# A recommendation tower on one core: a buffer for each id group, pair splits ahead of the first tile's evictions, and other work between a tile's last transposes and its dots

## The chip, the cores and the metric

The kernel runs on one core of a Trainium2 chip. The metric is the device time of one execution in microseconds (us), as a median of several runs. The engines are named as in the profile: PE (TensorE, matmuls; PEld its weight loads), DVE (VectorE), ACT (ScalarE), POOL (GpSimd), SP (SyncE, which only issues DMAs here). A queue name such as SPq stands for the DMA instructions that an engine issues.

## The reference

For 2048 samples, 26 embedding rows are looked up and put beside one dense vector; all pairs of the 27 vectors are multiplied; dense features and the 351 products go through a three-layer MLP.

```python
e = jnp.stack([tbl_0[ids[:, 0]], ..., tbl_25[ids[:, 25]]], axis=1)      # [2048, 26, 128]
combined = jnp.concatenate([dense[:, None, :], e], axis=1)               # [2048, 27, 128]
inter = jnp.einsum('bnd,bmd->bnm', combined, combined)[:, TRIU_I, TRIU_J]  # [2048, 351]
h = jnp.concatenate([dense, inter, dense], axis=1)                       # [2048, 607]
h = jnp.maximum(h @ W_top1 + b_top1, 0.0)                                # [2048, 512]
h = jnp.maximum(h @ W_top2 + b_top2, 0.0)                                # [2048, 256]
y = h @ W_top3                                                           # [2048, 1]
```

## The kernel before

The batch is cut into 16 tiles of 128 samples, two tiles (j = 0, 1) to a unit, so 8 units (u = 0 to 7; LAST is 7). Everything is float32; where a matmul needs it, an operand is split into a high and a low part.

The vectors come in two ways. 18 tables are **gathered**: POOL issues one indirect DMA for each table and tile (L435, 36 a unit, 288 in all) into `rows`, which has one place for each of a unit's two tiles. Four vectors make a bankful (g = 0 to 4, the last has three); a gather for the next unit waits until the transposes of this unit's bankful are done. PE transposes a bankful ("turn", L783) into PSUM, and ACT copies it to `E` (L599). The other 8 small tables stay in SBUF and are **looked up** by matmul ("look up", L769 and L770): DVE makes a one-hot matrix for each chunk of 125 table rows (L694; six tables have 8 chunks, the last two 10, 68 chunks a unit) into a ring `one_hot`, PE multiplies, ACT copies to `E` (L585). The ids of these 8 tables come spread over all partitions, in three groups a unit (tables 0 to 2, 3 to 5, 6 and 7), issued on SP by `load_ids` into `ids_spread` (L456).

With `E` filled, PE makes the products of each sample ("dots", L803) in two halves of a tile; ACT copies the first half to `prods` (L606), DVE the second (L726). SP stores a unit's `prods` to HBM (L489) and loads them back transposed as `pairs_t` (L385). ACT and DVE split them (`split_pairs`: `pairs_hi` L578, `pairs_lo` L717), and PE runs the MLP on them: four first-layer steps ("hidden" 0 to 3, L821 and L829), two second-layer steps ("hidden" 4 and 5, L845), and "scores" (L857). The MLP of unit u-1 thus runs in unit u. The last unit's own MLP runs by tiles at the end (`last_first_layer`, L869 and L879).

The order on PE is written out by hand in `tile_steps`. In unit u, PE looks up for unit u+1, transposes for unit u, and runs the MLP of unit u-1. Each engine walks the same list of steps and does its share, in order; semaphores join them. SP walks its own list: for each unit the third id group of the next unit, its dense rows, the first id group of the unit after it, then `move_unit` (stores, the second id group of the unit after next, loads of pairs):

```python
for u in range(LAST):
    load_ids((u + 1) * ID_GROUPS + 2)
    load_dense(u + 1)
    if u + 2 < UNITS:
        load_ids((u + 2) * ID_GROUPS)
    move_unit(u)
```

Of the kernel before, what the change touches and what calls it, by code (L numbers as in the profile page):

```python
# [60 lines left out]
H2_CHUNKS = HIDDEN2 // P  # L61
HIDDEN = H1_CHUNKS + H2_CHUNKS

ONE_HOT_RING = 20
ACC_BANKS = 4
STAGES_IN_E = 5
TABLES_IN_FLIGHT = 3
# [55 lines left out]
def tile_steps(u, j):  # L123

    if u == 0:
        yield from first_unit_steps(j)
    elif u == LAST:
        yield from last_unit_steps(j)
    elif j == 0:
        for g in range(BANKFULS):  # L130
            yield "look up", u + 1, g
            yield "turn", u, j, g
        yield "dots", u, j, 0
        yield "look up", u + 1, BANKFULS
        yield "dots", u, j, 1
    else:
        yield "look up", u + 1, BANKFULS + 1
        yield "turn", u, j, 0
        for g in range(1, 3):
            yield "hidden", u - 1, 2 * g - 2  # L140
            yield "hidden", u - 1, 2 * g - 1
            yield "turn", u, j, g
        for k in range(BANKFULS + 2, ONE_HOT_TABLES - 1):
            yield "look up", u + 1, k
        yield "turn", u, j, 3
        for i in range(H1_CHUNKS, HIDDEN):
            yield "hidden", u - 1, i
        yield "turn", u, j, 4
        yield "dots", u, j, 0
        yield "look up", u + 1, ONE_HOT_TABLES - 1  # L150
        yield "dots", u, j, 1
        yield "scores", u - 1


def last_unit_steps(j):

    u = LAST
    for g in range(BANKFULS):
        if j == 1 and g == BANKFULS - 1:
            yield "hidden", u - 1, H1_CHUNKS  # L160
        yield "turn", u, j, g
        if j == 1 and g < H1_CHUNKS:
            yield "hidden", u - 1, g
    yield "dots", u, j, 0
    if j == 1:
        yield "hidden", u - 1, H1_CHUNKS + 1
    yield "dots", u, j, 1
    if j == 1:
        yield "scores", u - 1


def last_mlp_steps():
# [38 lines left out]
def dlrm_tower(nc, dense, ids, one_hot_ids, tables, w1, w2, mlp_columns, out):  # L211
# [35 lines left out]
    with ctx:  # L247

        def sb(name, shape, dt=F32):
            return ctx.enter_context(nc.sbuf_tensor(name, shape, dt))  # L250
# [12 lines left out]
        table_lo = sb("table_lo", [P, total_chunks, DIM], F32R)  # L263
        row_number_i = sb("row_number_i", [P, len(chunk_kinds), max_chunks], I32)
        row_number = sb("row_number", [P, len(chunk_kinds), max_chunks])
        ids_spread = sb("ids_spread", [P, 2, PER_ID_GROUP, UNIT], I32)
        one_hot = sb("one_hot", [P, ONE_HOT_RING, UNIT], F32R)
        prods = sb("prods", [P, VECTORS, UNIT_GROUPS])
        dense_t = sb("dense_t", [P, 2, SAMPLES_PER_GROUP, TILES_PER_UNIT, GROUPS])
# [52 lines left out]
        hi_done = sem("hi_done")  # L322
        lo_done = sem("lo_done")
        row_number_done = sem("row_number_done")
        spread_landed = [sem(f"spread_landed{q}") for q in range(2)]
        one_hot_ready = sem("one_hot_ready")
        one_hot_used = sem("one_hot_used")
        mlp_done = sem("mlp_done")
# [118 lines left out]
        def _(sp):  # L447
            first_ids = TILES_PER_UNIT * FEATURES

            def load_ids(n):  # L450

                if n >= 2:
                    sp.wait_ge(one_hot_ready, made_for[n - 2])
                u, first = n // ID_GROUPS, n % ID_GROUPS * PER_ID_GROUP
                here = min(PER_ID_GROUP, ONE_HOT_TABLES - first)
                sp.dma_start(  # L456
                    ids_spread[:, n % 2, :here, :].rearrange("p k x -> p (k x)"),
                    one_hot_ids[u : u + 1, first * UNIT : (first + here) * UNIT].partition_broadcast(P),
                ).then_inc(spread_landed[n % 2], 16)

            def load_dense(u):

# [19 lines left out]
            def move_unit(u):  # L482

                for b in range(HALVES):
                    sp.wait_ge(dots_read[b], (u + 1) * TILES_PER_UNIT)
                if u >= 1:
                    sp.wait_ge(pairs_landed, u * LOADS)
                for s in range(SAMPLES_PER_GROUP):
                    sp.dma_start(products_store[:, :, s, :], prods[quadrant(s), :, :]).then_inc(prods_stored, 16)  # L489
                if u + 2 < UNITS:  # L490
                    load_ids((u + 2) * ID_GROUPS + 1)
                sp.wait_ge(prods_stored, (u + 1) * STORES)
                if u == 0:
                    sp.wait_ge(w1_ready, W1_READY)
                else:
                    sp.wait_ge(acc_read, ACC_USE["hidden", u - 1, H1_CHUNKS - 1] + 1)
                for part in range(PAIR_PARTS):
                    load_pairs(sp, part, slice(0, UNIT), pairs_landed)
# [20 lines left out]
            sp.dma_start(w2_sb[:], w2.rearrange("(c p) o -> p c o", p=P)).then_inc(weights_landed, 16)  # L519
            sp.dma_start(columns[:], mlp_columns).then_inc(weights_landed, 16)  # L520
            load_ids(4)

            for u in range(LAST):
                load_ids((u + 1) * ID_GROUPS + 2)
                load_dense(u + 1)
                if u + 2 < UNITS:
                    load_ids((u + 2) * ID_GROUPS)
                move_unit(u)
            for b in range(HALVES):
                sp.wait_ge(dots_done[b], LAST * TILES_PER_UNIT)  # L530
# [27 lines left out]
        def _(act):  # L558
# [82 lines left out]
            for u in range(UNITS):  # L641
                for j in range(TILES_PER_UNIT):
                    for kind, *x in tile_steps(u, j):
                        if kind == "look up":
                            lookup_out(*x)
                        elif kind == "turn":
                            if u >= 1 and j == 1 and x[2] == 0:
                                split_pairs(u - 1)
                            turn_out(*x)
                        elif kind == "dots":  # L650
                            if x[2] == 0:
                                dots_out(u, j)
                                if u == 0 and j == 0:
                                    split_w1()
                        elif kind == "hidden":
                            hidden_out((kind, *x), x[1], slice(0, UNIT))
                            if u == LAST and x[1] == HIDDEN - 1:
                                last_tile_out(act)
                                act.wait_ge(pairs_landed, LAST * LOADS)
                                store_last(act, 1, ACT_PART, last_stored[1])  # L660
                        else:
                            score_out((kind, *x), x[0] * TILES_PER_UNIT, TILES_PER_UNIT)
            for kind, *x in last_mlp_steps():
# [9 lines left out]
        def _(dve):  # L673
# [11 lines left out]
            def one_hots(u, k):  # L685

                r, kind = rows_of[k], chunk_kinds.index(chunks_of[k])
                n = u * ID_GROUPS + k // PER_ID_GROUP
                dve.wait_ge(spread_landed[n % 2], (n // 2 + 1) * 16)
                for c in range(chunks_of[k]):  # L690
                    i = first_hot[u, k] + c
                    if i >= ONE_HOT_RING:
                        dve.wait_ge(one_hot_used, i - ONE_HOT_RING + 1)
                    nc.vector.tensor_scalar(  # L694
                        one_hot[:r, i % ONE_HOT_RING, :], ids_spread[:r, n % 2, k % PER_ID_GROUP, :],
                        row_number[:r, kind, c : c + 1], None, ALU.is_equal,
                    ).then_inc(one_hot_ready, 1)

# [42 lines left out]
            for u in range(UNITS):  # L741
                for j in range(TILES_PER_UNIT):
                    for kind, *x in tile_steps(u, j):
                        if kind == "look up" and tuple(x) not in AFTER_DOTS.values():
                            one_hots(*x)
                        elif kind == "dots" and x[2] == 1:
# [2 lines left out]

                            if (u, j) in AFTER_DOTS:  # L750
                                one_hots(*AFTER_DOTS[u, j])
                            dots_out(u, j)
                            if u >= 1 and j == 0:
                                split_pairs(u - 1)

        @block.tensor
        def _(pe):
# [199 lines left out]
```

## Time and profile before

| what | value |
|---|---|
| median of 3 runs | 421.34 us (419.54 to 422.53) |
| the profiled execution, its time | 424.27 us |
| the profiled execution, its span | 422.5 us |
| mean granted TensorE clock | 0.947 of full speed |
| PE busy | 336.6 us |
| POOL busy | 278.9 us |
| DVE busy | 198.1 us |
| ACT busy | 167.9 us |

The span runs from the first to the last instruction; the profiled execution's time is 1.8 us longer. Matmuls are pipelined, so PE's busy time counts overlaps and is no measure of what it could do at best. Register, branch and DMA-issuing instructions don't count as busy, and neither does the gap between POOL's gathers.

### The profile page before, as it was taken

What the parts mean: (1) busy time and instruction counts of PE and PEld (TensorE: products, weight loads), DVE (VectorE), ACT (ScalarE), POOL (GpSimd) and SP (SyncE); (2) the same over time, 40 slices, a digit from 0 to 9 for tenths busy, and PEclk for the clock granted to TensorE, in tenths of its full rate; (3) what the DMA queues carried; (4) which work ended last, traced back from release to release, by engine and by line L of the source; (5) the groups of instructions that cost most, each with busy time, mean ns of one, the idle gap of its engine ahead of it and who ended that gap; (6) DMA issues with size and microseconds to landing.
All of it is one profiled execution on the core that took longest, in us unless ns stands there. A gap on an engine that the chain in (4) does not pass through costs nothing.

```text
span 422.5 us, 13976 instructions
## 1 busy us (share of the span) xinstructions
PE 336.6 (80%) x6088; PEld 309.2 (73%) x6088; DVE 198.1 (47%) x583; ACT 167.9 (40%) x322; POOL 278.9 (66%) x298
## 2 busy tenths in 40 slices
PE   0777498998889589868889688868889588867887
PEld 0766487897778578768779578758779577756887
DVE  1676659898605645158505646149415453001000
ACT  2253551254444235243444336243353234453422
POOL 6777777777777777777777777777577774730010
PEclk9988889999999899998999899998999799986999
DMA  6454563562324523273324523263314621245120
GB/s 167 166 181 176 183 195 95 129 173 66 105 54 113 163 54 106 53 186 90 108 53 115 162 53 101 59 172 104 97 44 96 181 55 43 58 105 129 30 42 15
DMA packets 47488, 45.13 MB, mean 107 GB/s; under 512 B 31916, under 2 KB 37763, under 8 KB 47428
## 3 DMA queue, kind: packets, MB, share of 16 engines
q1 hardware_dynamic: 37266, 25.11, 20.8%
q0 software_dynamic: 9312, 19.00, 17.4%
q8 instruction: 48, 0.79, 0.7%
q10 hardware_dynamic: 850, 0.15, 0.2%
q14 instruction: 12, 0.10, 0.1%
HBM read 38.24 MB, written 5.98 MB: 105 GB/s over the span
## 4 chain that ended last, share of the span: by engine, by line
PE 59%; DMA 19%; SPq 6%; DVE 5%; ACT 5%; issue 4%; ACTq 0%; DVEq 0%
PE acc L769 13%; PE dots L803 12%; PE acc L770 11%; PE acc L829 8%; DMA E<-table_in 7%; PE acc L845 7%; DMA ids_spread<-one_hot_ids_in 6%; SPq L489 6%; DMA late_stages<-table_in 4%; PE turned L783 4%; PE acc L821 2%; ACT E L585 2%; DVE one_hot L694 2%; DVE pairs_lo L717 2%; PE acc L879 1%
## 5 line engine op out<-in xcount | busy, mean ns | idle before, releaser
L435 POOL DMA_INDIRECT rows<-table_in,ids_all x288 | 276.5, 960 | 97.0 <-issue 81.1
L769 PE MATMUL acc<-one_hot,table_hi 125*128 125x256 f32 x544 | 152.6, 315 | 47.0 <-DVE one_hot L694 46.8
L694 DVE TENSOR_SCALAR one_hot<-ids_spread,row_number 125x256 fp32r<-125x256 int32 x544 | 169.7, 387 | 28.7 <-DMA ids_spread<-one_hot_ids_in 28.7
L769 PEld LDWEIGHTS acc<-one_hot,table_hi 125*128 125x128 f32 x544 | 113.7, 209 | 54.1 <-issue 36.8
L770 PE MATMUL acc<-one_hot,table_lo 125*128 125x256 f32 x544 | 144.2, 298 | 0.0
L770 PEld LDWEIGHTS acc<-one_hot,table_lo 125*128 125x128 f32 x544 | 114.0, 210 | 0.0
L585 ACT COPY E<-acc 128x128 f32<-128x128 f32 x128 | 41.0, 430 | 117.2 <-PE acc L770 117.2
L599 ACT COPY E<-turned 128x512 f32<-128x512 f32 (+1 forms) x80 | 84.6, 1087 | 0.8 <-PE turned L783 0.8
L803 PE MATMUL dots<-E 128*27 128x27 f32 x4096 | 54.7, 195 | 20.7 <-issue 9.7
L726 DVE COPY prods<-dots 128x432 f32<-128x432 f32 x16 | 9.7, 606 | 130.3 <-PE dots L803 130.3
L803 PEld LDWEIGHTS dots<-E 128*27 128x27 f32 x4096 | 45.2, 106 | 32.1 <-issue 18.7
L783 PE MATMUL turned<-identity,rows 128*128 128x128 f32 x304 | 47.9, 284 | 2.5 <-ACT E L599 2.5
L783 PEld LDWEIGHTS turned<-identity,rows 128*128 128x128 f32 x304 | 37.1, 148 | 4.1 <-issue 3.4
L829 PE MATMUL acc<-pairs_hi,w_pair_hi 117*128 117x256 f32 x84 | 28.9, 344 | 12.0 <-DVE pairs_lo L717 12.0
L845 PE MATMUL acc<-h,w_sb 128*128 128x256 f32 (+1 forms) x144 | 29.7, 358 | 0.0
L615 ACT ACTIVATE h<-acc,columns 128x256 f32<-128x256 f32 (+1 forms) x36 | 16.2, 450 | 32.2 <-PE acc L829 27.5
L829 PEld LDWEIGHTS acc<-pairs_hi,w_pair_hi 117*128 117x128 f32 x84 | 16.4, 195 | 15.5 <-DVE pairs_lo L717 14.9
L845 PEld LDWEIGHTS acc<-h,w_sb 128*128 128x128 f32 x144 | 24.5, 190 | 2.6
L829 PE MATMUL acc<-pairs_lo,w_pair_hi 117*128 117x256 f32 x84 | 24.1, 287 | 0.0
L829 PE MATMUL acc<-pairs_hi,w_pair_lo 117*128 117x256 f32 x84 | 24.0, 286 | 0.0
L606 ACT COPY prods<-dots 128x432 f32<-128x432 f32 x16 | 8.3, 519 | 33.9 <-PE dots L803 31.3
L393 POOL DMA_DIRECT2D products_scratch<-prods x1 | 1.0, 1007 | 29.9 <-DVE prods L726 29.9
(40 smaller groups left out, 155.3 us busy)
## 6 DMA issues: line engine op xcount, KB each, us to landing
ids_spread<-one_hot_ids_in SPq DMA_DIRECT2D x16, 384.0 KB
products_scratch<-prods SPq DMA_DIRECT2D x28, 182.2 KB
rows<-table_in,ids_all POOLq DMA_INDIRECT x288
E<-table_in SPq DMA_DIRECT2D x5, 500.0 KB
ids_spread<-one_hot_ids_in SPq DMA_DIRECT2D x8, 256.0 KB
pairs_t<-products_scratch SPq DMA_DIRECT2D x14, 117.0 KB
late_stages<-table_in SPq DMA_DIRECT2D x2, 625.0 KB
rows<-dense_in SPq DMA_DIRECT2D x8, 128.0 KB
```

Source lines behind the costliest of these rows:

```text
L435: pool.indirect_dma_start(out=rows[:, j, n, :], out_offset=None, in_=tables[f], in_offset=bass.IndirectOffsetOnAxis(ap=ids_all[:, col : co ...
L489: sp.dma_start(products_store[:, :, s, :], prods[quadrant(s), :, :]).then_inc(prods_stored, 16)
L585: last = nc.scalar.copy(e_slots(u % 2, j)[:, TRANSPOSED + k, :, :], bank[:, j * P : (j + 1) * P].rearrange("p (s g) -> p s g", g=GROUPS),)
L599: nc.scalar.copy(e_slots(u % 2, j)[:, n0 : n0 + n, :, :], src).then_inc(turned_read[bank], 1)
L615: last = nc.scalar.activation(h1[:, i, cols], src, ACT.Relu, bias=b1_sb[:, i : i + 1])
L694: nc.vector.tensor_scalar(one_hot[:r, i % ONE_HOT_RING, :], ids_spread[:r, n % 2, k % PER_ID_GROUP, :], row_number[:r, kind, c : c + 1], N ...
L769: nc.tensor.matmul(bank[:, :UNIT], table_hi[:r, c0 + c, :], hot, start=(c == 0), stop=False)
L770: nc.tensor.matmul(bank[:, :UNIT], table_lo[:r, c0 + c, :], hot, start=False, stop=(c == chunks_of[k] - 1)).then_inc(one_hot_used, 1)
L783: last = nc.tensor.transpose(turned[i % 2][:, n, :], rows[:, j, table, :], identity[:])
L803: last = nc.tensor.matmul(dots[half][s * QUADRANT : s * QUADRANT + VECTORS, x, :VECTORS], vectors, vectors, start=True, stop=True,)
L829: last = nc.tensor.matmul(bank, w[:PAIR_ROWS, c, outs], x[:PAIR_ROWS, c, :], start=False, stop=(c == PAIR_CHUNKS - 1 and x is pairs_lo),)
L845: last = nc.tensor.matmul(bank, w2_sb[:, c, outs], h1[:, c, cols], start=(c == 0), stop=(c == H1_CHUNKS - 1))
```

## The change

Three things are moved. First, `ids_spread` has three buffers in place of two, one for each id group, each with a semaphore; a load of a group waits for the one-hots of the same group one unit before, in place of those of the group two before. SP issues the first two groups of the unit after next together, right behind the dense rows, and the third behind the stores. The ring `one_hot` shrinks from 20 to 17 chunks. Second, the pair splits on ACT and DVE stand ahead of the first tile's evictions of dots (in the last unit on ACT ahead of the fourth bankful's). Third, in the first tile of a unit the last two turns stand together and the fifth look-up behind them; in the second tile a second-layer step stands between the last turn and the dots; in the last unit the MLP of unit 6 is spread over both tiles, and none of it is left between or behind the last dots.

```diff
-ONE_HOT_RING = 20
+ONE_HOT_RING = 17
...
     elif j == 0:
-        for g in range(BANKFULS):
+        for g in range(BANKFULS - 1):
             yield "look up", u + 1, g
             yield "turn", u, j, g
+        yield "turn", u, j, BANKFULS - 1
+        yield "look up", u + 1, BANKFULS - 1
         yield "dots", u, j, 0
         yield "look up", u + 1, BANKFULS
         yield "dots", u, j, 1
...
-        yield "turn", u, j, 3
-        for i in range(H1_CHUNKS, HIDDEN):
-            yield "hidden", u - 1, i
-        yield "turn", u, j, 4
+        for g in range(3, BANKFULS):
+            yield "turn", u, j, g
+            yield "hidden", u - 1, H1_CHUNKS + g - 3
         yield "dots", u, j, 0
...
 def last_unit_steps(j):
     u = LAST
-    for g in range(BANKFULS):
-        if j == 1 and g == BANKFULS - 1:
-            yield "hidden", u - 1, H1_CHUNKS
-        yield "turn", u, j, g
-        if j == 1 and g < H1_CHUNKS:
-            yield "hidden", u - 1, g
-    yield "dots", u, j, 0
-    if j == 1:
-        yield "hidden", u - 1, H1_CHUNKS + 1
-    yield "dots", u, j, 1
-    if j == 1:
-        yield "scores", u - 1
+    if j == 0:
+        for g in range(BANKFULS):
+            yield "turn", u, j, g
+            if g >= BANKFULS - 2:
+                yield "hidden", u - 1, g - (BANKFULS - 2)
+        yield "dots", u, j, 0
+        yield "hidden", u - 1, 2
+        yield "dots", u, j, 1
+    else:
+        for g in range(BANKFULS):
+            if g < 3:
+                yield "hidden", u - 1, g + 3
+            elif g == 3:
+                yield "scores", u - 1
+            yield "turn", u, j, g
+        yield "dots", u, j, 0
+        yield "dots", u, j, 1
...
-        ids_spread = sb("ids_spread", [P, 2, PER_ID_GROUP, UNIT], I32)
+        ids_spread = sb("ids_spread", [P, ID_GROUPS, PER_ID_GROUP, UNIT], I32)
...
-                if n >= 2:
-                    sp.wait_ge(one_hot_ready, made_for[n - 2])
+                if n >= ID_GROUPS:
+                    sp.wait_ge(one_hot_ready, made_for[n - ID_GROUPS])
...
                 if u + 2 < UNITS:
-                    load_ids((u + 2) * ID_GROUPS + 1)
+                    load_ids((u + 2) * ID_GROUPS + 2)
...
             load_ids(4)
+            load_ids(5)
             for u in range(LAST):
-                load_ids((u + 1) * ID_GROUPS + 2)
                 load_dense(u + 1)
                 if u + 2 < UNITS:
                     load_ids((u + 2) * ID_GROUPS)
+                    load_ids((u + 2) * ID_GROUPS + 1)
                 move_unit(u)
...
-                            if u >= 1 and j == 1 and x[2] == 0:
+                            if (u, j, x[2]) == (LAST, 0, BANKFULS - 2):
                                 split_pairs(u - 1)
                             turn_out(*x)
                         elif kind == "dots":
                             if x[2] == 0:
+                                if 1 <= u < LAST and j == 0:
+                                    split_pairs(u - 1)
                                 dots_out(u, j)
...
-                            dots_out(u, j)
                             if u >= 1 and j == 0:
                                 split_pairs(u - 1)
+                            dots_out(u, j)
```

On SP, one unit's DMAs in the steady part (`ids_spread` 128x768 is a first or second id group, 128x512 a third). Before:

```order
L466 DMA rows<-dense_in 128x2x128
L456 DMA ids_spread<-one_hot_ids_in 128x768
L489 DMA products_scratch<-prods 729x1x64 x4
L456 DMA ids_spread<-one_hot_ids_in 128x768
L385 DMA pairs_t<-products_scratch 117x1x256 x2
L385 DMA pairs_t<-products_scratch 104x1x256
L385 DMA pairs_t<-products_scratch 13x256
L456 DMA ids_spread<-one_hot_ids_in 128x512
```

And in the changed kernel, the same unit:

```order
L474 DMA rows<-dense_in 128x2x128
L464 DMA ids_spread<-one_hot_ids_in 128x768 x2
L497 DMA products_scratch<-prods 729x1x64 x4
L464 DMA ids_spread<-one_hot_ids_in 128x512
L392 DMA pairs_t<-products_scratch 117x1x256 x2
L392 DMA pairs_t<-products_scratch 104x1x256
L392 DMA pairs_t<-products_scratch 13x256
```

The second id group (the second 128x768 row) moved from behind the stores of a unit to ahead of them.

On ACT, the end of a unit's first tile and the start of its second (L599 is a bankful's copy, L585 a look-up's, L578 the split, L606 the first half of the dots). Before:

```order
L585 COPY E<-acc 128x4x32 x2
L599 COPY E<-turned 128x3x4x32
L606 COPY prods<-dots 128x27x16
L585 COPY E<-acc 128x4x32 x4
L578 CAST pairs_hi<-pairs_t 117x768
L598 COPY dense_t<-turned 128x4x32
```

And in the changed kernel:

```order
L608 COPY E<-turned 128x3x4x32
L594 COPY E<-acc 128x4x32 x2
L587 CAST pairs_hi<-pairs_t 117x768
L615 COPY prods<-dots 128x27x16
L594 COPY E<-acc 128x4x32 x4
L607 COPY dense_t<-turned 128x4x32
```

The split moved ahead of the copy of the dots, and a look-up's copy now follows the last bankful's.

On PE, the end of the last unit, from the second-layer steps of unit 6 to the first matmuls of the last MLP. Before:

```order
L845 MATMUL acc<-h,w_sb 128x256 x4
L783 MATMUL turned<-identity,rows 128x128 x3
L803 MATMUL dots<-E 27x27 x64
L845 MATMUL acc<-h,w_sb 128x256 x4
L803 MATMUL dots<-E 27x27 x64
L857 MATMUL acc<-columns,h_first 128x1
L857 MATMUL acc<-columns,h 128x1
L857 MATMUL acc<-columns,h_first 128x1
L857 MATMUL acc<-columns,h 128x1
L869 MATMUL acc<-dense_t,w_dense 128x128 x4
```

And in the changed kernel:

```order
L856 MATMUL acc<-h,w_sb 128x256 x4
L794 MATMUL turned<-identity,rows 128x128 x4
L868 MATMUL acc<-columns,h_first 128x1
L868 MATMUL acc<-columns,h 128x1
L868 MATMUL acc<-columns,h_first 128x1
L868 MATMUL acc<-columns,h 128x1
L794 MATMUL turned<-identity,rows 128x128 x7
L814 MATMUL dots<-E 27x27 x128
L880 MATMUL acc<-dense_t,w_dense 128x128 x4
```

Both second-layer steps and the scores moved ahead of the last two turns; both halves of the last dots stand in a row.

## Rows read from the trace of the kernel before

**Rows 1.** Waits: engine, line, released by: total us, times, longest us.

```profile
PE acc L769 <- DVE one_hot L694: 46.8, 15, 12.2
...
PE acc L829 <- DVE pairs_lo L717: 12.0, 7, 2.7
PE dots L803 <- issue: 9.7, 9, 1.7
PE dots L803 <- ACT E L599: 7.5, 7, 1.1
```

**Rows 2.** Timeline of SP, units 3 and 4: start us, us, instruction.

```profile
205.32 0.47 SPq L456 DMA_DIRECT2D ids_spread<-one_hot_ids_in  x1
225.90 4.19 SPq L489 DMA_DIRECT2D products_scratch<-prods  x4
230.13 1.49 SPq L456 DMA_DIRECT2D ids_spread<-one_hot_ids_in  x1
233.56 2.84 SPq L385 DMA_DIRECT2D pairs_t<-products_scratch  x4
```

**Rows 3.** Timeline of DVE in unit 4; in brackets idle before, releaser.

```profile
236.09 10.84 DVE L694 TENSOR_SCALAR one_hot<-ids_spread,row_number 125x256 fp32r<-125x256 int32 x34 [5.39 <-DMA ids_spread<-one_hot_ids_in]
```

**Rows 4.** Timeline of PE, first tiles of units 2, 3 and 6.

```profile
141.40 0.55 PE L769 MATMUL acc<-one_hot,table_hi 125*128 125x256 f32 x1 [4.54 <-DVE one_hot L694]
...
182.73 0.36 PE L769 MATMUL acc<-one_hot,table_hi 125*128 125x256 f32 x1
...
184.65 0.60 PE L783 MATMUL turned<-identity,rows 128*128 128x128 f32 x4
189.02 0.55 PE L769 MATMUL acc<-one_hot,table_hi 125*128 125x256 f32 x1 [3.77 <-DVE one_hot L694]
...
333.35 0.55 PE L769 MATMUL acc<-one_hot,table_hi 125*128 125x256 f32 x1 [4.44 <-DVE one_hot L694]
```

**Rows 5.** Busy time by engine in a stretch, granted clock third from the end.

```profile
189.00:192.40 3.40, 3.38 (x16) 3.40 (x17) 3.40 (x12) 0.00 (x0) 2.49 (x4) 0.52 0.63 205
```

**Rows 6.** Waits of POOL.

```profile
POOL rows L435 <- issue: 81.1, 266, 0.3
...
POOL rows L435 <- PE turned L783: 14.6, 21, 3.4
```

**Rows 7.** Timeline of POOL: the 234th gather, the longest wait, the last gather.

```profile
298.70 0.94 POOL L435 DMA_INDIRECT rows<-table_in,ids_all  x1 [0.31 <-issue]
...
351.23 0.94 POOL L435 DMA_INDIRECT rows<-table_in,ids_all  x1 [3.45 <-PE turned L783]
...
373.96 0.94 POOL L435 DMA_INDIRECT rows<-table_in,ids_all  x1 [0.30 <-issue]
```

**Rows 8.** DMA issues of the page: the last number is us from issue to landing.

```profile
pairs_t<-products_scratch POOLq DMA_DIRECT2D x1, 6.5 KB, 2.9
```

**Rows 9.** Timeline of PE, last turn of unit 6's first tile.

```profile
340.24 0.49 PE L783 MATMUL turned<-identity,rows 128*128 128x128 f32 x3
```

**Rows 10.** The chain that ended last, from 369 us on: start us, us, what.

```profile
370.99 0.62 DVE prods L726
...
381.84 2.74 DMA pairs_t<-products_scratch
...
386.55 2.06 PE acc L829 x9
...
397.05 0.33 PE turned L783 x3
...
398.46 1.26 PE dots L803 x78
399.72 1.92 PE acc L845 x8
...
403.47 0.62 DVE prods L726
...
414.63 2.68 PE acc L879 x24
```

More of the change, by code:

```diff
@@ L324, in dlrm_tower @@
         row_number_done = sem("row_number_done")
-        spread_landed = [sem(f"spread_landed{q}") for q in range(2)]
+        spread_landed = [sem(f"spread_landed{q}") for q in range(ID_GROUPS)]
         one_hot_ready = sem("one_hot_ready")
@@ L450, in load_ids @@
             def load_ids(n):
-                if n >= 2:
-                    sp.wait_ge(one_hot_ready, made_for[n - 2])
-                u, first = n // ID_GROUPS, n % ID_GROUPS * PER_ID_GROUP
+                if n >= ID_GROUPS:
+                    sp.wait_ge(one_hot_ready, made_for[n - ID_GROUPS])
+                u, group = n // ID_GROUPS, n % ID_GROUPS
+                first = group * PER_ID_GROUP
                 here = min(PER_ID_GROUP, ONE_HOT_TABLES - first)
                 sp.dma_start(
-                    ids_spread[:, n % 2, :here, :].rearrange("p k x -> p (k x)"),
+                    ids_spread[:, group, :here, :].rearrange("p k x -> p (k x)"),
                     one_hot_ids[u : u + 1, first * UNIT : (first + here) * UNIT].partition_broadcast(P),
-                ).then_inc(spread_landed[n % 2], 16)
+                ).then_inc(spread_landed[group], 16)
             def load_dense(u):
@@ L654, in _ @@
                                     split_w1()
-                        elif kind == "hidden":
-                            hidden_out((kind, *x), x[1], slice(0, UNIT))
-                            if u == LAST and x[1] == HIDDEN - 1:
+                            elif (u, j) == (LAST, 1):
                                 last_tile_out(act)
@@ L660, in _ @@
                                 store_last(act, 1, ACT_PART, last_stored[1])
+                        elif kind == "hidden":
+                            hidden_out((kind, *x), x[1], slice(0, UNIT))
                         else:
@@ L687, in one_hots @@
                 r, kind = rows_of[k], chunk_kinds.index(chunks_of[k])
-                n = u * ID_GROUPS + k // PER_ID_GROUP
-                dve.wait_ge(spread_landed[n % 2], (n // 2 + 1) * 16)
+                group = k // PER_ID_GROUP
+                dve.wait_ge(spread_landed[group], (u + 1) * 16)
                 for c in range(chunks_of[k]):
@@ L694, in one_hots @@
                     nc.vector.tensor_scalar(
-                        one_hot[:r, i % ONE_HOT_RING, :], ids_spread[:r, n % 2, k % PER_ID_GROUP, :],
+                        one_hot[:r, i % ONE_HOT_RING, :], ids_spread[:r, group, k % PER_ID_GROUP, :],
                         row_number[:r, kind, c : c + 1], None, ALU.is_equal,
```

## Prediction

> **What bounds the kernel now.** I read four views in this order: the table of waits, the timeline of PE through one unit, the timelines of what PE waits for, and then POOL's, because a gain on PE is worth only what the next engine lets through.
>
> The waits show one large entry on PE in the steady part: look-ups that wait for one-hots, 46.8 us in 15 waits [rows 1]. Part of that is the start of the kernel (the longest, 12.2, is the very first look-up), where nothing changes. The rest has a pattern: in the first tile of units 2 to 6, at the fourth look-up, PE stands still for 3.8 to 4.5 us (three of the five stand in [rows 4]). Five times a mean of 4.2 is 21 us. What it waits for is seen on DVE, which itself sat idle 5.4 us until ids landed [rows 3], and on SP: that id group was issued at 230.13, behind four stores that began at 225.90 and that had to wait for the unit's last dots [rows 2]. The transfer takes 5.9 us from there to DVE's start at 236.09. The wait costs more than itself. A look-up of 8 chunks normally takes 1.9 us (182.73 to 184.65, where the turn begins); the one after the wait takes 3.4, at a granted clock of 0.52 [rows 4, 5], that is at TensorE's lower level of 1.2 GHz. That adds 1.5 us each time, 7.5 in all.
>
> Three smaller waits come once in each of units 1 to 6: both tiles' dots wait about 1.1 us for the copy of the last bankful (under "ACT E" for the first tile, under "issue" for the second), and the first hidden step waits 1.55 for the low part of the pairs (12.0 less the last unit's 2.7, over six) [rows 1]. Together 3.7 us a unit, 22 in all.
>
> **POOL is nearly a bound as well.** Its gathers follow each other with a fixed gap of 0.30 us 266 times; it waited for PE only 21 times, 14.6 us together [rows 6], the worst late in the run [rows 7]. Take the ordinary gap off those waits (21 x 0.30 = 6.3) and 8.3 us are left that a faster PE could give back. The last gather, issued at 373.96 [rows 7], can thus start at 365.7 at the earliest: 288 gathers at this pace take that long whatever PE does.
>
> **The change, part by part.** *Id groups.* The second group is now issued where the first was, at the place of the 205.32 row, some 25 us earlier [rows 2]. The one-hots whose buffer it overwrites were made by then: the old load at that place waited for the same ones. DVE's wait should go whole, with PE's 21 us and the 7.5 of low clock. In the old place stands the third group, with 256 KB in place of 384 and needed only after six more look-ups. What is late next on DVE: it makes a chunk in 0.32 us (10.84 / 34, [rows 3]), 8 in 2.55, and PE uses 8 and a turn in 2.27. DVE enters a unit one look-up ahead, and I find it still ahead at the fifth look-up by about 1 us. The smaller ring takes a lead of at most 17 chunks away from 20, more than that head start needs; I cost it at nothing. If DVE did pace PE, it would cost 0.3 a look-up, 1.5 a unit.
>
> *Turns, look-up, dots.* Between the first tile's last turn and its dots there is now 1.9 us of look-up, while ACT copies two bankfuls; between the second tile's, 1.9 us of a second-layer step (the L845 row, [rows 10]). Both exceed the 1.1 us wait. I take both waits as gone but for 0.1 or so.
>
> *Pair splits.* Done before the dots' copies they are ready some 5 us before the first hidden step, and 1.55 goes. ACT and DVE, being in order, may now stand waiting for the pairs with copies queued behind; that is a rival, below.
>
> *The last unit.* The trip from the end of unit 6's dots through HBM to the first hidden step took 15.6 us (370.99 to 386.55, [rows 10]), and PE filled part of it with dots of unit 7's first tile. In the new order those come behind hidden 0 and 1, so after the trip: two halves at 1.3 to 1.9 us, +3.6 at that point. In exchange, hidden 5 (1.92, at 399.72) no longer stands between the last dots' halves.
>
> **The sum.** On PE alone, relief ahead of unit 7 is 21 + 7.5 + 22 = 50 us. POOL doesn't let that through. The last turn of unit 6's first tile stood at 340.24 [rows 9]; less 21 + 7.5 + 5 x 3.7 it would come at 293. Its last gather, the 234th, is issued at 298.70 [rows 7] and lands later. For a gather's landing no row exists, since nothing waited for one; the nearest is POOL's other load, 2.9 us from issue [rows 8]. The ends are 0.94, the instruction itself, and 5.9, an id group's [rows 2, 3]. I take 2.9, the same queue. So that turn waits until 301.6, 8 us for its rows, and from about unit 5 on the gathers set the pace. The last gather lands at 365.7 + 2.9 = 368.6.
>
> The Trainium skill ("DMA: Bandwidth & Descriptors", section "Anatomy of one DMA — SWDGE (gpsimd) path") puts a DMA issued by POOL at 2.0 us plus its bytes over 436 GB/s; a gather of 64 KB would by that estimate land after 2.15 us, and the sum would be 0.75 lower. No run here shows it yet.
>
> Can PE be ready at 368.6? From 301.6, the rest of unit 6 took 30.75 before (340.24 to 370.99); less 3.7 of waits, plus the 1.9 of look-up that now follows the turn, plus about 2 us for the second tile's last rows (18 gathers take 22.5 us, PE's way there about 20.5): dots end at 332.5. Add the trip of 15.6: the first hidden step at 348. From there to the last turn PE took 10.5 before (386.55 to 397.05); now also 3.6 of dots, 1.9 of hidden 5, two turns of 0.35 and the scores, which I estimate at 1: 17.7, so 365.8. That is 3 us ahead of the gathers; the gathers end last, but not by much. From the last turn to the end of the dots it was 6.4 (397.05 to 403.47), less hidden 5's 1.9 is 4.5; from there to the end of the span 19.0, the last tile's trip and its MLP, unchanged. Span: 368.6 + 4.5 + 19.0 = 392.1. PE sits idle for most of 3 us before that last turn, so I add half of the 1.5 that a low clock cost: 392.9. Plus 1.8 outside the span: 394.7, against 424.27 in the profiled execution; the median of the runs lies 2.9 below that execution, so **391.8 us**.
>
> **The rivals.** (a) *PE's own chain ends last.* After waits for rows in units 5 to 7 and the idle 15.6 us before the first hidden step, PE could stay at 1.2 GHz through the last unit. For it: the low clock behind each wait [rows 5], and the first nine hidden matmuls at 2.06 us [rows 10]. Against it: in rows 5 the clock was back within one look-up. If most of the 17.7 us ran at half speed (dots less so), the last turn would come 5 to 9 us later than 368.6, and the time would be 397 to 401. The Trainium skill ("TensorE: Matmul & The Clock Gate", section "HAM oscillation — how this bites in real kernels") says that a kernel whose TensorE waits for data between bursts starts every burst at the low rate; by that rule each wait for rows is paid again, and this trace agrees with the 1.5 us behind each wait for ids. (b) *The change doesn't do what it says*, because the second id group still lands late. Against it: 25 us of lead for a transfer of 6. Then only the 22 goes: dots of unit 6 end at 349, hidden 0 at 364.6, the last turn at 382, the time is 404. (c) *Slower:* ACT stands at the split until the pairs land. Before, they landed 13.9 us after the dots' end (233.56 + 2.84 + 2.74 is 239.1; the dots ended at 225.2, which is the stores' start less DVE's 0.62, [rows 2, 10]); PE now reaches the end of the next dots' first half after 14.1 and the first hidden step after 20.5, and the two splits need 1.8. So it decides from a landing 18.7 us after the dots; past that, each us costs six. To pass 421 the pairs would have to land some 11 us later than they do. Nothing moved onto that path; one group on it is smaller.
>
> **How the numbers follow.** Forecast (gathers end last) 0.77, time 388 to 397; (a) 0.13, 397 to 401; (b) 0.05, 404; (c) 0.03, over 421; no effect that a measurement can tell, for a reason I don't see, 0.02. A measurement of this kernel can tell about 1%, 4 us. The low end takes off the clock's 0.75, the shortest landing (2.0) and the spread of the runs (1.8): 387. The high end takes in (a): 402. Faster by over 1%: the forecast, (a) and (b), 0.95; same 0.02; slower 0.03.
>
> **What would show it.** In the changed kernel's profile DVE waits for ids no more in the steady part, and the fourth look-up follows the third turn at once. POOL's waits for PE fall from 14.6 us to about its ordinary gaps, and its last gather is issued near 365.7. PE has a new wait, for `rows`, at the first tile's last turns of units 5 and 6 (8 us in unit 6) and at the last turns of unit 7. The dots' and the pairs' small waits are gone in units 1 to 6, while the first hidden step of unit 7 waits longer than 2.7 us. I am wrong if POOL waits for PE anywhere by more than a us or two, or if the last turn follows the scores without a wait.

## The result and the profile after

The change takes 396.83 us, median of 4 runs (395.02 to 398.31), against 420.95 for the kernel before (4 runs on the same chip): ratio 0.9424, 95% interval 0.9365 to 0.9483, 24 us faster. The forecast was 391.8, so the time came out 5.0 us later, inside the range. The profiled execution took 398.31 us, its span is 396.5 and its mean granted clock 0.931.

The waits of the changed kernel (engine, line, released by: total us, times, longest us), PE's and POOL's, answer to [rows 1, 6]:

```profile
PE turned L794 <- DMA rows<-table_in,ids_all: 24.6, 12, 4.2
PE acc L780 <- DVE one_hot L705: 23.9, 10, 12.1
PE acc L840 <- DVE pairs_lo L728: 4.4, 1, 4.4
PE dots L814 <- issue: 2.6, 2, 1.6
...
POOL rows L442 <- issue: 87.2, 286, 0.3
...
POOL rows L442 <- PE turned L794: 0.3, 1, 0.3
```

PE's ten waits for one-hots all lie in the first 69 us; the five waits of 4 us in units 2 to 6 are gone. So are the dots' and the pairs' small waits but for those of the last unit. In their place stands a wait that the kernel before did not have, 24.6 us for gathered rows. POOL no longer waits for PE (14.6 us in 21 waits before, [rows 6]); one gather follows the other to the end.

The timeline of SP in the unit of [rows 2], then DVE's wait of [rows 3] one unit on:

```profile
184.03 1.25 SPq L464 DMA_DIRECT2D ids_spread<-one_hot_ids_in  x2
201.31 4.60 SPq L497 DMA_DIRECT2D products_scratch<-prods  x4
206.31 0.88 SPq L464 DMA_DIRECT2D ids_spread<-one_hot_ids_in  x1
```

```profile
232.58 2.12 DVE L705 TENSOR_SCALAR one_hot<-ids_spread,row_number 125x256 fp32r<-125x256 int32 x7 [4.37 <-DMA ids_spread<-one_hot_ids_in]
```

Two groups are issued together, 17 us ahead of the stores. The DVE row is from unit 4, whose pair of groups SP issued at 227.44. DVE still waits for ids once in each of five units (3.9 to 4.7 us), now for the pair of groups. But at that point it has run ahead of PE, and no look-up waits for it. An idle time of 5.4 us on DVE cost PE 4 us a unit before; one of 4.4 costs it nothing now.

The timeline of PE, its waits from unit 4 on (start us, us, instructions; in brackets idle before, releaser), answers to [rows 4, 9]:

```profile
214.75 0.55 PE L794 MATMUL turned<-identity,rows 128*128 128x128 f32 x3 [2.98 <-DMA rows<-table_in,ids_all]
...
305.12 0.90 PE L794 MATMUL turned<-identity,rows 128*128 128x128 f32 x3 [3.20 <-DMA rows<-table_in,ids_all]
...
341.25 1.11 PE L794 MATMUL turned<-identity,rows 128*128 128x128 f32 x4 [4.19 <-DMA rows<-table_in,ids_all]
345.37 1.11 PE L794 MATMUL turned<-identity,rows 128*128 128x128 f32 x4 [3.01 <-DMA rows<-table_in,ids_all]
351.70 0.58 PE L840 MATMUL acc<-pairs_hi,w_pair_hi 117*128 117x256 f32 x1 [4.36 <-DVE pairs_lo L728]
...
363.50 0.60 PE L794 MATMUL turned<-identity,rows 128*128 128x128 f32 x4
...
371.80 0.55 PE L794 MATMUL turned<-identity,rows 128*128 128x128 f32 x3 [1.56 <-DMA rows<-table_in,ids_all]
```

The waits for rows begin in unit 4. In the last unit they stand next to the trip of the pairs, so the two hide each other in part. After the two waits of 341.25 and 345.37 a turn of four takes 1.11 us, at a granted clock of 0.50; after the shorter waits of units 4 to 6 (0.7 to 1.4 us) it takes 0.66, at 1.00. The stretches of the last unit (length, busy time of PE, PEld, DVE, ACT, POOL with counts, granted clock, DMA share, GB/s) show it too:

```profile
335.00:351.00 16.00, 5.14 (x42) 3.74 (x30) 0.92 (x2) 4.66 (x7) 12.04 (x14) 0.61 0.59 155
351.00:372.00 21.00, 18.22 (x343) 16.15 (x344) 1.25 (x2) 9.21 (x15) 14.45 (x16) 0.89 0.36 84
372.00:378.50 6.50, 3.91 (x263) 3.54 (x262) 0.35 (x1) 1.37 (x2) 0.00 (x0) 0.74 0.07 19
```

PE is busy for 5.1 of 16 us and is granted 0.61 of its 2.4 GHz on average, much of it the lower level of 1.2; then it is busy again and the clock is back at 0.89.

The chain that ended last (start us, us, what) answers to [rows 10]:

```profile
367.83 0.94 POOL rows L442
...
369.08 2.67 DMA rows<-table_in,ids_all
...
371.80 0.55 PE turned L794 x3
372.34 0.99 issue
373.33 2.32 PE dots L814 x134
375.64 1.60 issue
377.25 0.88 PE dots L814 x58
...
378.15 0.62 DVE prods L737
```

Back from the last dots it runs through the landing of the last gather into POOL, gather after gather, as far back as the view follows it (356 us). Before, it ran through the trip of unit 6's pairs.

### The profile page after: what moved, and what is told of

Same layout as the page of the kernel before. It is cut to its first block and busy times, and to the rows that moved or that the text cites. A ratio compares the mean times of both kernels' runs of the same rounds, so it can differ in the third digit from the quotient of the medians.

```text
span 396.5 us, 13976 instructions
## 1 busy us (share of the span) xinstructions
PE 333.8 (84%) x6088; PEld 307.0 (77%) x6088; DVE 200.0 (50%) x583; ACT 170.9 (43%) x322; POOL 282.0 (71%) x298
## 5 line engine op out<-in xcount | busy, mean ns | idle before, releaser
L442 POOL DMA_INDIRECT rows<-table_in,ids_all x288 | 279.6, 971 | 89.0 <-issue 87.2
L705 DVE TENSOR_SCALAR one_hot<-ids_spread,row_number 125x256 fp32r<-125x256 int32 x544 | 172.1, 389 | 66.2 <-PE acc L781 43.7
L780 PE MATMUL acc<-one_hot,table_hi 125*128 125x256 f32 x544 | 149.1, 310 | 24.0 <-DVE one_hot L705 23.9
L781 PE MATMUL acc<-one_hot,table_lo 125*128 125x256 f32 x544 | 141.3, 294 | 0.0
L780 PEld LDWEIGHTS acc<-one_hot,table_hi 125*128 125x128 f32 x544 | 110.4, 203 | 29.3 <-DVE table_lo L690 13.2
L781 PEld LDWEIGHTS acc<-one_hot,table_lo 125*128 125x128 f32 x544 | 110.9, 204 | 0.0
L794 PE MATMUL turned<-identity,rows 128*128 128x128 f32 x304 | 49.0, 289 | 24.8 <-DMA rows<-table_in,ids_all 24.6
L814 PEld LDWEIGHTS dots<-E 128*27 128x27 f32 x4096 | 46.6, 109 | 17.0 <-issue 11.9
L832 PE MATMUL acc<-dense_t,w_dense 128*128 128x256 f32 x56 | 17.8, 401 | 0.0
L840 PEld LDWEIGHTS acc<-pairs_hi,w_pair_lo 117*128 117x128 f32 x84 | 16.4, 196 | 0.8
```

Of the source, the lines that this page charges most:

```text
L442: pool.indirect_dma_start(out=rows[:, j, n, :], out_offset=None, in_=tables[f], in_offset=bass.IndirectOffsetOnAxis(ap=ids_all[:, col : co ...
L705: nc.vector.tensor_scalar(one_hot[:r, i % ONE_HOT_RING, :], ids_spread[:r, group, k % PER_ID_GROUP, :], row_number[:r, kind, c : c + 1], N ...
L780: nc.tensor.matmul(bank[:, :UNIT], table_hi[:r, c0 + c, :], hot, start=(c == 0), stop=False)
L781: nc.tensor.matmul(bank[:, :UNIT], table_lo[:r, c0 + c, :], hot, start=False, stop=(c == chunks_of[k] - 1)).then_inc(one_hot_used, 1)
L794: last = nc.tensor.transpose(turned[i % 2][:, n, :], rows[:, j, table, :], identity[:])
L814: last = nc.tensor.matmul(dots[half][s * QUADRANT : s * QUADRANT + VECTORS, x, :VECTORS], vectors, vectors, start=True, stop=True,)
```

## Experiments

Each ratio is to runs of the kernel before beside it on the same chip, with its 95% interval. Theory: the gathers end last, one after the other, and set the time; the rivals say what else might.

**Which part gives the time.** First the kernel before with the id buffers alone:

```diff
-ONE_HOT_RING = 20
+ONE_HOT_RING = 17
...
-        ids_spread = sb("ids_spread", [P, 2, PER_ID_GROUP, UNIT], I32)
+        ids_spread = sb("ids_spread", [P, ID_GROUPS, PER_ID_GROUP, UNIT], I32)
...
-                if n >= 2:
-                    sp.wait_ge(one_hot_ready, made_for[n - 2])
+                if n >= ID_GROUPS:
+                    sp.wait_ge(one_hot_ready, made_for[n - ID_GROUPS])
```

(with SP's order of loads as in the change.)

> The kernel before with the id buffers alone: three buffers, the second group issued early, the ring of 17; splits and order as before. Theory (the gathers end last): PE loses only the 28.5 us of the one-hot wait and its low clock, so the small waits stay (1.1, 1.1 and 1.55 us a unit), but most of them hide in PE's waits for rows. Unit 6's dots end near 342, the pairs are ready near 358, the last turn would come near 368 and its rows land near 371: time 395 to 400, within 1% of the changed kernel. Rival (each small wait on PE counts): the 22 us stay on the path, time 413 to 419.

Measured: 400.01 us, ratio 0.9454 (0.9400 to 0.9508); the profiled execution took 396.05, its span is 394.2. The last gather is issued there at 366.36.

Then the change without the id buffers: order and splits as in the change, the lines above as before.

```diff
-ONE_HOT_RING = 17
+ONE_HOT_RING = 20
...
-        ids_spread = sb("ids_spread", [P, ID_GROUPS, PER_ID_GROUP, UNIT], I32)
+        ids_spread = sb("ids_spread", [P, 2, PER_ID_GROUP, UNIT], I32)
```

> The changed kernel with the id buffers undone: two buffers and the old issue order, ring of 20; splits and order of the change stay. Theory: PE saves only the small waits, 22 us by unit 7, the fourth look-up still waits about 4 us in units 2 to 6; dots of unit 6 end near 349, the last turn near 382, ahead of it no wait for rows: time 402 to 408. Rival (the gathers set the end whatever PE does): about 396.

Measured: 407.48 us, ratio 0.9589 (0.9526 to 0.9651). Its waits of PE, and the timeline of PE at two places:

```profile
PE acc L778 <- DVE one_hot L703: 45.7, 15, 12.1
PE acc L838 <- DVE pairs_lo L726: 10.5, 1, 10.5
```

```profile
271.05 0.55 PE L778 MATMUL acc<-one_hot,table_hi 125*128 125x256 f32 x1 [4.50 <-DVE one_hot L703]
...
363.79 0.58 PE L838 MATMUL acc<-pairs_hi,w_pair_hi 117*128 117x256 f32 x1 [10.54 <-DVE pairs_lo L726]
```

The waits for one-hots are all there. PE ends last here: the last gather is issued at 366.26, its rows are waited for by nobody, and the trip of unit 6's pairs lies bare for 10.5 us. So each half of the change helps alone (5.5% and 4.1%), but together they give about as much as the id buffers alone. To see how much the rest adds, both ran once more on one chip.

```diff
(the kernel before with the id buffers alone, as above)
```

> The kernel before with the id buffers alone, a second time, beside a third run of the whole change on the same chip. Theory (the gathers set the pace, the order and the splits only turn one wait into another): the last gather is issued between 365 and 369 us as in the change, and the two times differ by less than 1% (4 us). Rival (the order and the splits still save what they were forecast to save behind the last gather, chiefly the second-layer step of 2.0 us that stood between the halves of the last dots): this kernel is 2 to 4 us slower than the change, with the difference behind the last gather and not ahead of it.

```diff
(the change, nothing edited)
```

> The whole change once more, for the comparison with the id buffers alone on one chip. Theory: within 4 us of the id buffers alone, last gather near 369 us, last turn to the end of the dots 6 to 7 us against about 6.2 with the id buffers alone (there a second-layer step stands between the halves). Rival: 2 to 4 us faster than the id buffers alone.

Measured: id buffers alone 398.33 us, ratio 0.9427 (0.9378 to 0.9476); the change 397.46, ratio 0.9385 (0.9345 to 0.9425). The difference is 0.9 us by the medians and 1.8 by the ratios, below what the intervals can tell: no gain is shown, and the lower end of the rival's 2 to 4 us is not excluded. The waits of PE with the id buffers alone:

```profile
PE dots L805 <- issue: 9.8, 9, 1.3
PE acc L831 <- DVE pairs_lo L719: 9.3, 6, 1.6
PE dots L805 <- ACT E L601: 7.5, 7, 1.1
PE turned L785 <- DMA rows<-table_in,ids_all: 6.5, 4, 2.9
```

27 us of small waits stay (the first three rows), most of which the whole change removes. There, 24.6 us of waits for rows stand instead of 6.5. The order and the splits changed what PE waits for, and the rows come no sooner. They even come later: in the profiles of this pair the last gather is issued at 366.82 with the id buffers alone and at 369.16 in the change, because more of the change's gathers are long (below, "The long gathers": 7.5 us in all against 5.0). From the start of the last turn to the end of the span the change takes 25.7 us against 27.0. In these two executions, then, the order gains 1.3 us behind the gathers and loses more than that ahead of them. The end of the kernel with the id buffers alone, the last gather on POOL and then PE:

```profile
366.82 0.94 POOL L435 DMA_INDIRECT rows<-table_in,ids_all  x1 [0.30 <-issue]
```

```profile
369.41 0.49 PE L785 MATMUL turned<-identity,rows 128*128 128x128 f32 x3
370.99 1.26 PE L805 MATMUL dots<-E 128*27 128x27 f32 x128 [1.08 <-issue]
372.18 1.99 PE L847 MATMUL acc<-h,w_sb 128*128 128x256 f32 x8
374.10 1.60 PE L805 MATMUL dots<-E 128*27 128x27 f32 x128
```

PE comes to the last turn 2.6 us after the last gather's issue and needn't wait for it: both bounds meet there. From that turn to the end of the dots it takes 6.3 us with a second-layer step of 2.0 between the halves; the change without that step takes 6.35 (371.80 to 378.15 in the chain above). Why follows below.

**The last unit's order.** The change, with the last unit's steps and splits as before (the function's old body, [rows 9, 10] show its end):

```diff
 def last_unit_steps(j):
     u = LAST
+    for g in range(BANKFULS):
+        if j == 1 and g == BANKFULS - 1:
+            yield "hidden", u - 1, H1_CHUNKS
+        yield "turn", u, j, g
+        if j == 1 and g < H1_CHUNKS:
+            yield "hidden", u - 1, g
...
```

> The changed kernel with the last unit's order of before (the first tile's dots ahead of the pairs, hidden 5 between the last dots' halves). Theory: the last turn waits for its rows at the same time, near 371 us, with more room on PE (the first tile's dots are done early); behind it hidden 5 stands between the halves again, +1.9 us, but the 1.6 us gap between the halves goes: time within 2 us of the changed kernel. Rival (PE's own chain ends last): the 3.6 us of dots no longer behind the pairs come off the end, time 392 to 394.

Measured: 399.22 us, ratio 0.9410 (0.9352 to 0.9468), against 0.9424 (0.9365 to 0.9483) for the change in its own runs. No difference can be told. PE waits 27.8 us for rows, and the last gather is issued at 367.43. The last turn comes at 371.69, but not after a wait as expected: PE waits for the fourth bankful's rows (2.05 us, until 366.22) and its own steps fill the time from there. The chain runs through that bankful's last gather, and the order of the last unit is worth nothing that these runs can tell.

**Fewer gathers.** The theory's direct test is to take gathers out, first 60, later 12 (of 288), with the change on that chip beside the latter.

```diff
+            all_of = [n for n in bankful(g) if n > 0]
+            return all_of[:-1] if u >= 2 and g in (0, 1, 2, 3, 4) else all_of
```

> The changed kernel with 60 of the 288 gathers left out (the last of each bankful in units 2 to 7; the rows of an earlier unit stay in their place, so a part of the look-up is not computed). Theory (the gathers end last): POOL ends some 75 us earlier, no turn waits for rows, and PE's own chain shows: unit 6's dots end near 321, the pairs near 337, the last turn near 355, span 377 to 382, about 16 below the changed kernel's 396.5. Rival (PE's chain, low clock and trips in the last unit, end last anyway): span 392 or more.

Measured: 373.57 us (2 runs), ratio 0.8813 (0.8751 to 0.8874), span 370.5, below the 377 to 382 expected. No turn waits for rows. POOL waits for PE again (11.2 us in 12 waits).

```diff
+            return all_of[:-1] if u >= 2 and g in (2,) else all_of
```

> The changed kernel with 12 of the 288 gathers left out (the last of the third bankful of each tile in units 2 to 7; an earlier unit's row stays in its place). Theory (the gathers end last): 12 gathers at 1.25 us are 15 us; the last lands near 356, PE's own chain in the last unit ends between 350 and 356, so the time falls by 13 to 15 us. Rival (PE's chain through the last unit ends within 2 us of the gathers and does not move with them): it falls by 2 us at most.

```diff
(the change, nothing edited)
```

> The changed kernel once more, beside the three that follow. Ratio to before 0.94 to 0.95; last gather issued between 366 and 370 us, depending on how many gathers are stretched; a gap of 1.6 to 2.3 us inside the last tile's dots, which stand in one row on PE.

Measured: 382.38 us with 12 fewer, ratio 0.9014 (0.8978 to 0.9050); the change 397.08, ratio 0.9351 (0.9314 to 0.9388). That is 14.7 us for 12 gathers, 1.22 each, against 1.24 for an instruction and its gap (0.94 + 0.30, [rows 7]). The end of the kernel with 12 fewer on POOL, then on PE:

```profile
351.00 0.94 POOL L443 DMA_INDIRECT rows<-table_in,ids_all  x1 [0.30 <-issue]
```

```profile
336.20 0.58 PE L841 MATMUL acc<-pairs_hi,w_pair_hi 117*128 117x256 f32 x1 [5.33 <-DVE pairs_lo L729]
...
354.51 1.26 PE L795 MATMUL turned<-identity,rows 128*128 128x128 f32 x7
357.06 2.16 PE L815 MATMUL dots<-E 128*27 128x27 f32 x178 [1.28 <-ACT E L609]
360.98 0.94 PE L815 MATMUL dots<-E 128*27 128x27 f32 x78 [1.76 <-issue]
```

The last seven transposes run without a wait: at this point PE's own chain ends last, by the trip of unit 6's pairs. The theory holds for the change and stops holding at about 12 gathers fewer. Sixty fewer gave 23 us (by the two ratios on their chips, 0.8813 and 0.9351), far from 60 x 1.24, for the same reason.

**The halves of the last dots.** Behind the last turn the change takes 1.8 us more than forecast. A gap stands inside the dots (1.60 us in the chain). This edit fills it with the scores:

```diff
-            elif g == 3:
-                yield "scores", u - 1
             yield "turn", u, j, g
         yield "dots", u, j, 0
+        yield "scores", u - 1
         yield "dots", u, j, 1
```

> The changed kernel with the scores of unit 6 moved from ahead of the last two turns to between the halves of the last dots. Theory (PE runs out of instructions when 128 small dots matmuls stand in a row, as no semaphore explains the gap): the gap of 1.6 to 2.3 us goes, 0.9 of scores stands there instead, time 0.5 to 1.5 us below the changed kernel of the same call. Rival (the gap is a wait for ACT or DVE, which copy the first half): it stays behind the scores, time 0 to 1 us above.

Measured: 397.34 us, ratio 0.9347 (0.9304 to 0.9390), the change beside it 0.9351. The forecast gain of 0.5 to 1.5 is missed. The timeline of PE:

```profile
372.45 0.55 PE L793 MATMUL turned<-identity,rows 128*128 128x128 f32 x3 [0.66 <-DMA rows<-table_in,ids_all]
373.98 1.75 PE L813 MATMUL dots<-E 128*27 128x27 f32 x128 [0.99 <-issue]
375.67 0.59 PE L867 MATMUL acc<-columns,h_first 128*128 128x1 f32 x2
...
377.47 2.02 PE L813 MATMUL dots<-E 128*27 128x27 f32 x128
```

The gap is gone, but the scores take its place for 1.8 us and the second half takes 2.02, both at a granted clock of 0.50. From the last turn to the dots' end it is 7.0 us here, 6.35 in the change, where the clock was 0.50 up to the gap and 1.00 behind it. So to fill the gap with work was worth nothing: the dots' end comes no sooner. The rival, a wait for the copies on ACT or DVE, isn't borne out either: the time, 0.3 us above, lies in its range, but no gap stands behind the scores. It also fails on the place of the gap. In the seven profiles that have the two halves in a row at the end, the gap stands with 78 of the 256 matmul records left, inside the second half, where the code has no semaphore wait.

**The long gathers.** POOL was busy 282.0 us after and 278.9 before, with the same instructions. Gathers that begin while DVE subtracts two tensors take longer. One of them in the change, on POOL and on DVE:

```profile
263.48 0.94 POOL L442 DMA_INDIRECT rows<-table_in,ids_all  x1 [0.30 <-issue]
264.73 1.49 POOL L442 DMA_INDIRECT rows<-table_in,ids_all  x1 [0.30 <-issue]
```

```profile
264.46 0.94 DVE L728 TENSOR_TENSOR pairs_lo<-pairs_t,pairs_hi 117x768 fp32r<-117x768 f32 x1
```

DVE still had 0.67 us to go when the gather began, and the gather took 0.55 longer than its neighbour. The edit makes both subtractions (of tables and of pairs) instructions with one input:

```diff
-                nc.vector.tensor_tensor(
-                    pairs_lo[:PAIR_ROWS], pairs_t[:PAIR_ROWS], pairs_hi[:PAIR_ROWS].bitcast(F32), ALU.subtract
-                ).then_inc(pairs_ready, 1)
+                nc.vector.tensor_scalar(pairs_lo[:PAIR_ROWS], pairs_t[:PAIR_ROWS], 0.0, None, ALU.mult).then_inc(pairs_ready, 1)
```

> The changed kernel with the subtractions of table_lo and pairs_lo on DVE replaced by a multiplication of the one input by zero, so the low parts are not computed. Theory (a gather on POOL is stretched while DVE runs an operation with two inputs in SBUF): the gathers above 1 us, 18 of them in the changed kernel, fall to a few, POOL's busy time to 272 to 274, the last gather is issued at 361 to 363, and since the gathers set the end the time falls by 4 to 7 us. Rival (the stretch comes from DMA traffic): as many long gathers, same time.

Measured: 393.97 us, ratio 0.9289 (0.9249 to 0.9329), the change beside it 0.9351 (0.9314 to 0.9388). The medians differ by 3.1 us and the intervals just touch. The last gather, and the gather beside the pairs' instruction with the latter's row:

```profile
261.65 1.28 POOL L442 DMA_INDIRECT rows<-table_in,ids_all  x1 [0.30 <-issue]
...
364.86 0.94 POOL L442 DMA_INDIRECT rows<-table_in,ids_all  x1 [0.30 <-issue]
```

```profile
261.56 0.55 DVE L728 TENSOR_SCALAR pairs_lo<-pairs_t 117x768 fp32r<-117x768 f32 x1
```

The last gather is issued 3.9 us earlier than in the change beside it (368.74), and the time by which gathers exceed 0.944 us, summed over those above 0.97, falls from 7.4 to 3.5. The two agree. The sizes fall short of what was expected: 3.1 us and not 4 to 7, the last gather at 364.86 and not at 361 to 363, and 15 gathers above 1 us where "a few" were expected (the first profile of the change has 15 too, not 18).

The rows show why. In the first profile of the change 13 gathers begin inside a subtraction and are lengthened, and each is longer by the time that DVE still had to go, less 0.12 to 0.13 us. That leaves no part to DMA traffic. But beside the one-input form the same holds for the six gathers that begin inside it (0.34 us longer for 0.46 left at 261.65). Six more, which had begun 0.2 to 0.5 us ahead of such an instruction, are longer by 0.08 to 0.35; none that had begun ahead of a subtraction is longer by more than 0.05. So it isn't that a gather goes free beside one input: the instruction is shorter, 0.55 us against 0.94. That two inputs are the condition, as the theory had it, is not borne out.

By the Trainium skill ("SBUF — State Buffer", section "Who interferes with whom") a VectorE instruction with two inputs in SBUF contends with a GpSimd instruction that reads SBUF, and the second to issue is blocked until the first is done. By that rule the gather at 264.73 would be 0.67 us longer; it was 0.55, so the trace agrees in kind and nearly in size.

## Why the prediction was right or wrong

**The bound.** That POOL would be the bound with PE relieved, that it would no longer wait for PE, and that the time would follow the last gather: all shown, by the chain and by 14.7 us for 12 gathers.

**Id groups.** PE's 21 us of waits went, as said. The sign "DVE waits for ids no more" was wrong: DVE waits as often and nearly as long, but ahead of need. With the id buffers alone the sign holds (1.4 us in three waits), so it is the rest of the change that brings DVE to this point ahead of its ids. That the step gives the whole gain by itself, as far as these runs can tell, was not said.

**Turns, look-up, dots, pair splits.** The waits went as said. That they are worth little beside the id buffers follows from the sum, which had relief of 50 us on PE and let 30 through; the runs show 0.9 us by the medians, not told from nothing.

**Waits for rows.** In unit 6 they come to 4.6 us (1.39 and 3.20), not 8, and they begin in unit 4, not 5. The first hidden step of unit 7 comes at 351.7 (348 forecast) after a wait of 4.4. The last turn waits 1.56 in place of 2.8 (2.30 and 2.46 in the two repeats). PE thus had less in hand than I said, and rival (a) was nearer than its 0.13 told: PE would have been ready at 370.2, not 365.8 (unit 6's dots end 2.6 us later than forecast, the trip of the pairs takes 1.0 more, the steps behind it 0.8). But the clock in the last unit was back at 0.89 after 351 us, and (a) needed it low to the end. Rivals (b) and (c) did not happen: the ids came early, and no copy on ACT held PE up.

**The sum.** The step that failed is "288 gathers at this pace take that long whatever PE does": the last gather was issued at 369.08, not 365.7. Of these 3.4 us, 3.1 are longer gathers, by the same sum as above (7.7 in the change, 4.7 before). I had carried over the pace of the kernel before as if DVE's subtractions couldn't touch it; the run with one-input instructions shows that they do. Beside the pairs' subtraction stand 2.3 of the 3.1 (five of its seven instructions lengthen a gather, two before); 0.9 stand beside the tables' subtractions in the first 53 us, where the change moves little. Why more gathers fall on them in the change was not tested.

The second is "less hidden 5's 1.9 is 4.5" for the last turn to the end of the dots: it took 6.35. I added 0.8 for a low clock there and took the halves at full speed. Two halves in a row hold a gap inside the second, which the kernel before showed too. There, in unit 7's first tile:

```profile
380.57 1.60 PE L803 MATMUL dots<-E 128*27 128x27 f32 x114 [1.70 <-issue]
```

This is the longest wait of the row "PE dots <- issue" in [rows 1]; I read that row as a mean and did not look where its longest stood. Taking hidden 5 away from between the halves brought the gap in its place, and nothing of the 1.9 us was won. The low clock, for which I had added, isn't what cost it: from the first of these dots to the restart behind the gap it is 3.9 us in the change, at 0.50 up to the gap, and 3.9 with 12 gathers fewer, at 1.00.

The other terms: the landing took 2.67 us, not 2.9, and the tail from the end of the dots 18.35, not 19.0. Against the forecast span of 392.9, the last turn came 3.2 later (371.80 against 368.6), the dots took 1.85 more, the tail 0.65 less, and the 0.8 that I had added for the clock was part of the dots: +3.6, which is 396.5. The other 1.4 us lie between execution and median: the median lies 1.5 below the profiled execution, and I took 2.9 from the runs before.

The Trainium skill's estimate ("DMA: Bandwidth & Descriptors", section "Anatomy of one DMA — SWDGE (gpsimd) path") of 2.15 us for a gather is 0.5 short of the 2.67 in the chain, which runs from issue to PE's start.

## What to carry to other kernels

When a wait is removed, ask which resource works back to back behind it, and count its work to the end: here 288 gathers at 1.24 us were the floor, and the order and the splits could do little more than trade one wait for another. Before an edit that moves work from between two steps, look up how those two steps run when they stand in a row in the same trace. The pace of an engine taken from one trace holds only if what runs beside it stays the same; the few longest rows of a group, set beside what the other engines do at that time, show what lengthens it.

## What the runs showed of the hardware

- An indirect DMA on POOL that begins while DVE subtracts two tensors in SBUF is lengthened until shortly before that instruction's end: by the time left less 0.12 to 0.13 us, in all 13 cases of the change (1.49 us where 0.67 was left, 0.94 for its neighbours). This sums to 7.3 of the 7.7 us. A one-input instruction lengthens it by the same rule (six cases, up to 1.31), and also when it starts 0.2 to 0.5 us behind the gather.
- Where two halves of dots (128 matmul records each) stand in a row, PE stops inside the second: with 78 records left in the seven profiles that end so (1.5 to 2.3 us), with 114 left in unit 7's first tile in the four that keep the old order there (0.4 to 1.7). From the first of these dots to the restart it is 3.6 to 4.2 us, whether the granted clock ahead of the stop is 1.00 (12 gathers fewer) or 0.50 (the change). The profile names no releaser but "issue". A fixed place in the program fits PE running out of instructions, but no view here shows that, so why it stops is open.
